# Eight-layer network, sorted experts: GpSimd does one small addition and a drain behind each scatter of a tile's results

## The chip, the cores and the metric

The kernel runs on one core of one Trainium2 chip. The metric is the device time of one execution in microseconds (us). Inputs lie in HBM when it starts, and all arithmetic of the network is in the program.

## The reference

A chain of eight layers adds to a residual of 4096 tokens by 128 channels: linear attention, a gated feed-forward, causal softmax attention, a mixture of 16 experts, a gated delta rule, a GELU feed-forward, a block that mixes attention with a state-space branch and has 8 experts inside, and a last mixture of 8 experts. Only the two mixtures of 8 experts matter here. Cut to what they compute (`x` is 4096 x 128, F is 256):

```python
# inside layer 7 (weights normalised by their sum)
probs = softmax(flat @ Wg); topp, topi = top_k(probs, 2)
out = sum over the 2 chosen e of topp_e * ((silu(flat @ W1[e]) * (flat @ W3[e])) @ W2[e])
# layer 8 (weights: softmax over the two chosen probabilities)
act_BSEF = silu(einsum('BSD,EDF->BSEF', x, kernel_gating_EDF))
up_BSEF = einsum('BSD,EDF->BSEF', x, kernel_up_EDF)
down_BSED = einsum('BSEF,EFD->BSED', act_BSEF * up_BSEF, kernel_down_EFD)
out_BSD = einsum('BSED,BSE->BSD', down_BSED, full_weights_BSE)
```

## The kernel before

The program is a row of phases. In each, every engine runs its own list of instructions, written out by hand; at a phase's end every engine drains and adds one to a semaphore (L183), and all wait until the five have done so. Nothing schedules the instructions: their order on an engine is that of the code.

Each of the two mixtures of 8 experts takes three phases. In the first, while the router's choices are made, GpSimd scatters every token's row twice, once for each chosen expert, into a table in HBM sorted by expert (`rows_m` for layer 7, `rows_f` for layer 8; `Dispatch.send`, L2639 to L2643). In layer 7 GpSimd also names the rows ahead of a batch of four scatters, with a copy and a drain (`Dispatch.name`, L2628 and L2629). In layer 8 VectorE does that copy. In the second phase, `phase_sorted_experts` (L2687), the sorted rows are worked through in `SORTED` = 2 * 32 + 7 = 71 tiles of 128 rows, each tile with one expert's weights. In the third, SyncE reads the results back from `results` in HBM by token, and VectorE adds them with their weights.

For tile j in `phase_sorted_experts`:

- SyncE loads the rows, 64.5 KB, into one of 16 buffers `xin` (`IN`), once the scatter of tile j-16 has landed. In layer 7's phase it also loads the last layer's weights in 12 pieces, one every fourth tile (`late_load`).
- TensorE transposes tile j+4, does the four gate and up matmuls of tile j (L2754) and the four halves of the down projection of tile j-3 (L2763). The projection of a tile waits until the output of the tile two before it has been read out of PSUM (`out_read`).
- ScalarE keeps the transposed tile and the expert's weights and does the Silu (L2802).
- VectorE multiplies (L2816), and copies the finished tile out of PSUM into one of four buffers `y` (`OUT`): L2825 in layer 7, L2823 in layer 8. Ahead of that copy it waits until the scatter of four tiles before has landed (`landed`, L2712).
- GpSimd scatters the tile's 128 rows of 512 bytes to `results`. This loop is the place of the change:

```python
for j in range(SORTED):
    wait(pool, "out_read", j)
    landed(pool, j - 4)
    pool.indirect_dma_start(results, ..., y[:, j % OUT, :], None).then_inc(stores[j % 4].sem, 16)
```

`Kernel.step` (L169 to L172) exists already, and is called in other phases: one addition of two columns of 128 x 1 into a third of a small array that nothing else reads, and a drain behind it. The attention phase of layer 7 calls it ahead of each pair of small operations (L1225), between scatters of `Dispatch.send`.

Of the kernel before, what the change touches and what calls it, by code (L numbers as in the profile page):

```python
# [2686 lines left out]
def phase_sorted_experts(k, d, w, results, arrive, affine=None, scale=None, beside=None, load=None, pieces=1):  # L2687
# [17 lines left out]
    def wait(eng, name, j):  # L2705

        if there(j):
            eng.wait_ge(e[name].sem, e[name].at(j))

    def landed(eng, j):  # L2710
        if there(j):
            eng.wait_ge(stores[j % 4].sem, stores[j % 4].at(j // 4))  # L2712
# [117 lines left out]
    def pool(pool):  # L2830
        for j in range(SORTED):
            wait(pool, "out_read", j)
            landed(pool, j - 4)
            pool.indirect_dma_start(results, bass.IndirectOffsetOnAxis(ap=names[:, j % IN, P:P + 1], axis=0),  # L2834
                                    y[:, j % OUT, :], None).then_inc(stores[j % 4].sem, 16)
        for j in range(SORTED - OUT, SORTED):
            landed(pool, j)

    k.add_phase(sp=sp, pe=pe, act=act, dve=dve, pool=pool)


# [397 lines left out]
```

## Time and profile before

| | |
|---|---|
| time before, median of 3 runs (lowest to highest) | 1993.42 us (1987.94 to 2000.63) |
| the profiled execution: its time, its span | 1993.0 us, 1991.2 us |
| experts of layer 7: first scatter of results to last | 1578.4 to 1694.5 us |
| experts of layer 8: first scatter of results to last | 1843.4 to 1958.1 us |
| scatters of results, GpSimd | 142, 957 ns each |
| mean TensorE clock granted over the span | 0.887 |

The profile shows one execution. Its rows give, for each engine, busy time and what ended an idle stretch; an engine's queue (POOLq for GpSimd, SPq for SyncE) holds drains, waits and DMA issues, which are not counted as busy. POOL is GpSimd, DVE is VectorE, ACT is ScalarE, PE and PEld are TensorE's matmuls and weight loads. A row DMA_INDIRECT is GpSimd's own part of a scatter; the transfer lands later. TensorE's ends are modelled. The times of runs stand 0.65% apart, and a change of less than 1% would not be told from none.

### The profile page before, as it was taken

The page shows a single profiled execution, that of the slowest core. Times are in us where ns is not written, and L with a number is a line of the kernel's source. Part 1 is how long each engine was busy: PE and PEld are TensorE (multiplying, and loading weights), DVE is VectorE, ACT ScalarE, POOL GpSimd, SP SyncE. Part 2 cuts the span into 40 slices and gives each one's busy share as a digit, 9 for nine tenths or more (in the row PEclk, how much of TensorE's full clock was granted, in tenths as well). Part 3 has the DMA queues.
Part 4 walks back from the last instruction along what each step waited for, and adds up shares of the span by engine and source line. Part 5 has one row for each costly group of instructions (what it writes and reads, how often), then busy time and mean ns, then how long its engine had stood idle before and what let it go on. Part 6 is the DMA issues. An engine that isn't in the chain of part 4 may idle for free. (4 is left out here: it accounts for less than half of the span.)

```text
span 1991.2 us, 46758 instructions
## 1 busy us (share of the span) xinstructions
PE 1569.3 (79%) x16783; PEld 1154.1 (58%) x16783; DVE 1133.8 (57%) x3048; ACT 844.6 (42%) x1634; POOL 565.8 (28%) x782
## 2 busy tenths in 40 slices
PE   5788999999488879699997866888887488343992
PEld 3645666666255656478885644555554488242882
DVE  5755677777544447446644567787784343552434
ACT  2422455565211115334432335666564476002763
POOL 4111011111111102423312211123333355384554
PEclk9989899999799998799997977899897799555996
DMA  4000222221089400000001001222220243221224
GB/s 175 1 2 12 64 56 61 56 56 45 0 271 317 132 1 1 1 4 3 3 4 65 1 1 43 65 72 71 71 79 20 64 116 86 80 68 44 78 79 145
DMA packets 84683, 124.99 MB, mean 63 GB/s; under 512 B 17328, under 2 KB 70576, under 8 KB 82928
## 3 DMA queue, kind: packets, MB, share of 16 engines
q1 hardware_dynamic: 75824, 104.30, 18.2%
q0 software_dynamic: 8640, 17.78, 2.5%
q8 instruction: 137, 2.24, 0.5%
q14 instruction: 82, 0.67, 0.1%
HBM read 67.47 MB, written 55.59 MB: 62 GB/s over the span
## 5 line engine op out<-in xcount | busy, mean ns | idle before, releaser
L1535 DVE TENSOR_REDUCE small<-ps 128x8 f32<-128x1024 f32 (+1 forms) x256 | 311.9, 1223 | 111.9 <-PE ps L1321 70.5
L1462 ACT ACTIVATE scr<-ps 128x1024 f32<-128x1024 f32 x256 | 262.0, 1023 | 220.0 <-PE ps L1296 121.2
L244 POOL TENSOR_TENSOR rstd<-vare,neghalf 128x4 f32<-128x4 f32 (+1 forms) x72 | 63.2, 878 | 572.6 <-DVE vare L223 572.4
L2834 POOL DMA_INDIRECT results<-scr x142 | 135.9, 957 | 140.2 <-DVE scr L2823 57.6
L1334 PE MATMUL ps<-scr 128*32 128x256 f32 x2048 | 168.3, 402 | 0.2 <-ACT scr L1462 0.2
L1283 PEld LDWEIGHTS ps<-scr_r 32*128 32x128 f32 x1024 | 79.7, 189 | 144.1 <-ACT scr L1462 75.7
L1283 PE MATMUL ps<-scr_r 32*128 32x256 f32 x1024 | 132.5, 336 | 29.1 <-ACT scr L1462 18.7
L2754 PE MATMUL ps<-scr 128*128 128x128 f32 x1136 | 152.8, 278 | 0.9 <-ACT scr L2781 0.9
L1314 PE MATMUL ps<-scr_r 32*128 32x256 f32 x1024 | 135.4, 346 | 10.2 <-DMA scr_r<-scr_r 5.7
L2754 PEld LDWEIGHTS ps<-scr 128*128 128x128 f32 x1136 | 141.2, 195 | 1.3 <-issue 1.3
L1919 PE MATMUL ps<-scr 64*64 64x64 f32 x4480 | 120.1, 223 | 13.6 <-DVE scr L2209 7.0
L1919 PEld LDWEIGHTS ps<-scr 64*64 64x64 f32 x4480 | 107.7, 135 | 39.6 <-ACT scr L2107 10.8
L2816 DVE TENSOR_TENSOR scr<-ps,scr 128x256 f32<-128x256 f32 x142 | 60.2, 424 | 111.3 <-ACT scr L2802 86.3
L787 ACT ACTIVATE scr<-ps 128x512 f32<-128x512 f32 x72 | 43.0, 597 | 181.9 <-PE ps L721 181.9
L171 POOL TENSOR_TENSOR neghalf<-neghalf 128x1 f32<-128x1 f32 x80 | 15.3, 192 | 341.1 <-DVE small L1542 158.5
L719 PE MATMUL ps<-XT,region 128*128 128x512 f32 (+1 forms) x144 | 78.6, 628 | 39.0 <-DVEq L183 19.6
L1289 PE MATMUL ps<-scr_r 32*128 32x256 f32 x1024 | 105.8, 282 | 0.0
L1314 PEld LDWEIGHTS ps<-scr_r 32*128 32x128 f32 x1024 | 80.9, 196 | 13.6 <-issue 5.5
L741 PEld LDWEIGHTS ps<-region,scr 128*128 128x128 f32 x576 | 71.8, 191 | 25.1 <-DVE scr L852 14.5
L2746 PE MATMUL ps<-w_const,scr 128*128 128x128 f32 x142 | 40.9, 288 | 55.5 <-DMA scr<-rows_f 29.0
L1289 PEld LDWEIGHTS ps<-scr_r 32*128 32x128 f32 x1024 | 82.8, 192 | 0.0
L741 PE MATMUL ps<-region,scr 128*128 128x128 f32 x576 | 78.5, 279 | 5.3 <-DVE scr L852 5.3
(410 smaller groups left out, 3534.4 us busy)
## 6 DMA issues: line engine op xcount, KB each, us to landing
scr_r<-scr_r SPq DMA_DIRECT2D x512, 64.0 KB
rows_m<-kinds SPq DMA_DIRECT2D x8, 2064.0 KB, 31.0
rows_f<-kinds SPq DMA_DIRECT2D x8, 2064.0 KB, 76.9
scr<-results SPq DMA_DIRECT2D x32, 256.0 KB
scr<-rows_m SPq DMA_DIRECT2D x71, 64.5 KB
scr<-rows_f SPq DMA_DIRECT2D x71, 64.5 KB
scr<-in_l3m SPq DMA_DIRECT2D x1, 3072.0 KB, 10.0
results<-scr POOLq DMA_INDIRECT x142
```

The lines of the kernel that those rows point to most:

```text
L244: pool.tensor_tensor(k.rstd[:, 0:self.J], k.vare[:, 0:self.J], k.neghalf[:, 0:self.J], ALU.pow).then_inc(self.e["rstd_ready"].sem, 1)
L719: ins = pe.matmul(ps[:, s, :], gate[:, c * P:(c + 1) * P], x, start=True, stop=True)
L741: ins = pe.matmul(ps[:, 4 + y % 2, j * P:(j + 1) * P], hT[:, c % 2, j * P:(j + 1) * P], down[:, c * P:(c + 1) * P], start=(c % per_y == 0 ...
L1283: pe.matmul(ps[:, 4 + r % 2, kt * 256:kt * 256 + 256], ka[t, par, g, kt * P:kt * P + P], qa[t, par, g, :], start=(kt == 0), stop=False, sk ...
L1289: ins = pe.matmul(ps[:, 4 + r % 2, kt * 256:kt * 256 + 256], sel[t, g % 2, kt, :], mt[t, half, :], start=False, stop=not causal, skip_grou ...
L1314: ins = pe.matmul(ps[:, 2 * x + a, qt * 256:qt * 256 + 256], qa[t, par, g, qt * P:qt * P + P], ka[t, par, g, :], start=(qt == 0), stop=not ...
L1334: ins = pe.matmul(ps[32 * r:32 * r + 32, 6, col:col + 256], Vp[:, c % 2, 4 * kt + r, at:at + 32], PT[:, g % 2, r, kt * 256:kt * 256 + 256] ...
L1462: act.activation(PT[:, g % 2, 2 * x:2 * x + 2, :], ps[:, 4:6, :], ACT.Exp).then_inc(e["prob_ready"].sem, 1)
L1535: dve.tensor_reduce(nf[:, half, 0:blocks, at:at + 2].rearrange("p q a -> p a q"), ps[:, 2 * (p % 2):2 * (p % 2) + 2, :].rearrange("p a (q ...
L1919: return pe.matmul(out, left, right, start=start, stop=stop, tile_position=pos, skip_group_check=True)
L2754: ins = pe.matmul(hidden_at(j)[:, 256 * n + P * c:256 * n + P * c + P], here[:, j % DEEP, n, P * c:P * c + P], xT[:, j % DEEP, :], start=T ...
L2834: pool.indirect_dma_start(results, bass.IndirectOffsetOnAxis(ap=names[:, j % IN, P:P + 1], axis=0), y[:, j % OUT, :], None).then_inc(store ...
```

## The change

Behind each scatter of results GpSimd now does `k.step(pool)`: the addition and the drain.

```diff
@@ phase_sorted_experts, pool
             landed(pool, j - 4)
             pool.indirect_dma_start(results, bass.IndirectOffsetOnAxis(ap=names[:, j % IN, P:P + 1], axis=0),
                                     y[:, j % OUT, :], None).then_inc(stores[j % 4].sem, 16)
+            k.step(pool)
         for j in range(SORTED - OUT, SORTED):
             landed(pool, j)
```

The function that it calls:

```python
def step(self, pool):
    pool.tensor_tensor(self.neghalf[:, 62:63], self.neghalf[:, 60:61], self.neghalf[:, 61:62], ALU.add)
    pool.drain()
```

GpSimd's instructions at the start of the experts of layer 7, before (L2642 are the last scatters of rows into the sorted table; the names in brackets are the semaphores that a row waits for; drains have no rows of their own here):

```order
L2628 COPY XT<-xn 128x4 [waits scatter_1,places]
L2642 DMA rows_m<-XT,small 33664x129 x4
L2834 DMA results<-scr 10112x128 [waits scatter_2,scatter_3,scatter_1,scatter_0,out_read,phase_end]
L2834 DMA results<-scr 10112x128 [waits out_read] x3
L2834 DMA results<-scr 10112x128 [waits scatter_0,out_read]
L2834 DMA results<-scr 10112x128 [waits scatter_1,out_read]
```

The same place now:

```order
L2834 DMA results<-scr 10112x128 [waits scatter_2,scatter_3,scatter_1,scatter_0,out_read,phase_end]
L171 TENSOR_TENSOR neghalf<-neghalf 128x1
L2834 DMA results<-scr 10112x128 [waits out_read]
L171 TENSOR_TENSOR neghalf<-neghalf 128x1
L2834 DMA results<-scr 10112x128 [waits out_read]
```

Each of the 142 scatters of the two phases has the addition behind it, the last one of a phase too, and nothing else on any engine has moved.

## Rows read from the trace of the kernel before

**Rows 1.** stretches of the two expert phases, first scatter to last

```profile
core 0: us, PE busy (x) PEld busy (x) DVE busy (x) ACT busy (x) POOL busy (x), PEclk, DMA share, GB/s
1578.40:1694.50 116.10, 102.01 (x855) 96.27 (x853) 52.03 (x170) 79.68 (x193) 66.97 (x70) 0.99 0.36 101
1843.40:1958.10 114.70, 102.11 (x855) 96.08 (x853) 45.05 (x142) 72.55 (x196) 66.99 (x71) 0.99 0.25 74
```

**Rows 2.** the scatters of results, of layer 7 and of layer 8 (ns min/median/max)

```profile
L2834 POOL DMA_INDIRECT results<-scr x71: 952/957/967, 1578.4 to 1694.5; - x71
...
L2834 POOL DMA_INDIRECT results<-scr x71: 952/957/967, 1843.4 to 1958.1; - x71
```

**Rows 3.** time line of GpSimd and VectorE, layer 8, a round of three tiles

```profile
1862.46 0.96 POOL L2834 DMA_INDIRECT results<-scr  x1 [1.44 <-DVE scr L2823]
...
1863.72 0.96 POOL L2834 DMA_INDIRECT results<-scr  x1 [0.30 <-issue]
...
1864.99 0.95 POOL L2834 DMA_INDIRECT results<-scr  x1 [0.30 <-issue]
...
1866.81 0.29 DVE L2823 COPY scr<-ps 128x128 f32<-128x128 f32 x1 [1.68 <-PE ps L2763]
...
1867.37 0.95 POOL L2834 DMA_INDIRECT results<-scr  x1 [1.43 <-DVE scr L2823]
```

**Rows 4.** the chain around the end of the experts of layer 7

```profile
1694.52 2.21 DMA results<-scr
...
1696.85 5.84 POOLq L183
1702.71 0.33 SPq L2855
```

**Rows 5.** time line of GpSimd, the addition of step, layer 7; two of its drains

```profile
1323.41 0.96 POOL L2642 DMA_INDIRECT rows_m<-XT,small  x1 [0.30 <-issue]
1325.04 0.19 POOL L171 TENSOR_TENSOR neghalf<-neghalf 128x1 f32<-128x1 f32 x1 [0.67 <-issue]
1326.00 0.24 POOL L1228 CAST scr_r<-small 128x64 fp32r<-128x64 f32 x1 [0.77 <-issue]
...
L172 POOLq DRAIN  x1: 923/923/923, 1325.0 to 1325.0; - x1
...
L172 POOLq DRAIN  x1: 2739/2739/2739, 1397.8 to 1397.8; - x1
```

**Rows 6.** two other drains at a phase's end (POOLq)

```profile
L183 POOLq DRAIN  x1: 5264/5264/5264, 1820.8 to 1820.8; - x1
...
L183 POOLq DRAIN  x1: 371/371/371, 1560.6 to 1560.6; - x1
```

**Rows 7.** time line of GpSimd, scatters, a copy and drain, layer 7

```profile
1521.67 0.96 POOL L2642 DMA_INDIRECT rows_m<-XT,small  x1 [0.30 <-issue]
1522.70 0.19 POOL L2628 COPY XT<-xn 128x4 int32<-128x4 int32 x1
1524.91 0.98 POOL L2642 DMA_INDIRECT rows_m<-XT,small  x1 [2.02 <-issue]
...
1543.09 0.96 POOL L2642 DMA_INDIRECT rows_m<-XT,small  x1 [0.30 <-issue]
1544.05 0.21 POOL L2628 COPY XT<-xn 128x4 int32<-128x4 int32 x1
1546.38 0.98 POOL L2642 DMA_INDIRECT rows_m<-XT,small  x1 [2.12 <-issue]
```

**Rows 8.** the drains behind those two copies (POOLq)

```profile
L2629 POOLq DRAIN  x1: 1487/1487/1487, 1522.7 to 1522.7; - x1
...
L2629 POOLq DRAIN  x1: 2812/2812/2812, 1542.8 to 1542.8; - x1
```

**Rows 9.** the page, 40 equal slices: TensorE busy tenths, its clock in tenths

```profile
PE   5788999999488879699997866888887488343992
...
PEclk9989899999799998799997977899897799555996
```

## The prediction

> **What bounds the kernel now.** I read the stretches first. In the two expert phases the program is close to TensorE's pace: from the first scatter of results to the last TensorE is busy 102.0 of 116.1 us in layer 7 and 102.1 of 114.7 us in layer 8, at a granted clock of 0.99 [rows 1]. That is 102.1 / 71 = 1.44 us of matmuls a tile, against 116.1 / 70 = 1.66 and 114.7 / 70 = 1.64 us from scatter to scatter [rows 2]. GpSimd is busy 67 us of each, 0.957 us a scatter.
>
> Then the time line, to see how much room GpSimd has. Its scatters start in groups of three, 1.26 us apart (1862.46, 1863.72, 1864.99), and then it waits 1.43 us for VectorE's copy of the next tile, which began at 1866.81 and itself waited for TensorE; the next group begins at 1867.37 [rows 3]. So three tiles take 4.91 us, of which GpSimd needs 3 * 1.26 = 3.78. It has 1.13 us of room in three tiles, 0.38 us a tile. What is added behind a scatter is free up to 0.38 us and is on the path that ends the phase above it, 142 times.
>
> The end of the phase is the other place. The last transfer of results lands 2.21 us after its scatter began; then GpSimd's closing drain takes 5.84 us, and only behind it does the next phase begin, with SyncE's load at 1702.71 [rows 4]. The chain has the same row at the end of layer 8's experts, so there are two.
>
> **What the change adds.** 142 additions of 0.19 us [rows 5], and 142 drains. The addition alone would be hidden. What a drain costs is the question, and it is not one number. Three kinds stand in the trace.
>
> A drain with nothing to wait for but many scatters since the last drain: 5264 ns where 64 had gone by, 371 ns with 4 [rows 6], 5836 ns with 71 [rows 4]. (5264 - 371) / 60 = 0.082 us a scatter and (5836 - 5264) / 7 = 0.082 us: the drain does 0.082 us of bookkeeping for each scatter since the last drain. All of this is due at some time; done tile by tile, it leaves the phase's end.
>
> A drain that comes soon after a scatter. At 1521.67 a scatter of rows begins, a copy follows at 1522.70, its drain takes 1487 ns from 1522.7 [rows 7, 8] and so ends at 1524.16, 2.49 us after the scatter began. The second one has its last scatter at 1543.09 and ends at 1542.83 + 2.81 = 1545.64, 2.55 us after it. With `step` itself the scatter is at 1323.41, the addition at 1325.04 and the drain of 923 ns ends at 1325.92: 2.51 us [rows 5]. The starts of these drains differ by up to a microsecond and their ends do not. They end where the transfer has landed (2.21 us, [rows 4]) and some 0.3 us have gone by. I take it that **the drain waits for the scatter's transfer**.
>
> A scatter behind such a drain. From 1521.67 to 1524.91 is 3.24 us, from 1543.09 to 1546.38 is 3.29 us [rows 7]: scatter, one small operation, drain, scatter, which is what the changed loop does for every tile. The next scatter begins 0.74 to 0.75 us after the drain's end, where two scatters without a drain have 0.30 us between them [rows 3]. I take the middle, **3.27 us a tile**. The operation is a copy there and an addition here, both 0.19 us.
>
> So GpSimd's 1.26 us a tile becomes 3.27, far above TensorE's 1.64, and GpSimd sets the pace of both phases. What is late next doesn't matter: VectorE's copy of a tile waits for the scatter of four tiles before, which the drain has already waited for, and TensorE stops on `out_read` until a buffer is free.
>
> **The sum.**
> - Layer 7: 70 steps from the first scatter to the last, 70 * 3.27 = 228.9 us in place of 116.1: +112.8.
> - Layer 8: 228.9 in place of 114.7: +114.2.
> - Late transfers. A drain of 2739 ns in place of 923 [rows 5] shows what it costs when a scatter's transfer is held up by other transfers: 1.8 us, and it now goes straight into the pace. In layer 7's phase 12 pieces of the last layer's weights come in. None held up to all 12 held up is 0 to 22 us; I take 6, since a piece's transfer and a scatter's rarely meet at 3.27 us a tile.
> - Closing drains. From the last scatter's start to the end of the closing drain was 1696.85 + 5.84 - 1694.52 = 8.17 us. Now the last `step`'s drain ends at 2.5 and the closing one has no scatter left: at most the 0.37 us of [rows 6], so 2.9. 2 * -5.2 = -10.4, with -11 and 0 (if the bookkeeping is done at the end all the same) as its ends.
>
> +112.8 + 114.2 + 6 - 10.4 = +222.6 us on the profiled execution's 1993.0 us: 2215.6, say **2216 us**. The median of the runs shown, 1993.42, is 0.4 us from the profiled one, so no correction. The times shown lie 0.65% apart; less than 1% would not be told from no change.
>
> **TensorE's clock** doesn't alter this. With tiles 3.27 us apart it is busy 44% of the time and the clock may fall to the lower of its two levels: in the slices with TensorE at three or four tenths the granted clock is 0.5 [rows 9]. At half speed its 1.44 us are 2.88, still below 3.27.
>
> **Rivals.**
> - *The next scatter's preparation overlaps the drain.* Then the gap behind a drain is 0.30 and not 0.75, 2.80 us a tile: 2 * 70 * 2.80 = 392 in place of 230.8, +161.2 - 10.4 + 6 = +157, 2150 us. Against it: both pairs in [rows 7] have 0.75. For it: there GpSimd had to take up four new scatters, here always the same one. 10%.
> - *The drain doesn't wait for the transfer* when nothing behind it does. Then a tile is addition at 1.03 us (the copy's place at 1522.70), 0.46 for operation and drain, 0.75 to the next scatter: 2.24 us, 313.6 - 230.8 - 10.4 = +72, 2065 us. Against it speak the three ends at 2.5 us. 5%.
> - *Hidden, and a little faster.* If drain and addition run while the scatter's tail does, GpSimd needs 1.26 + 0.19 + 0.08 = 1.53 us a tile, under the 1.64; nothing is lost in the phases and the two closing drains give 10.4 us back: 1983 us. It decides at 0.38 us a tile of added time. For it: scatters start every 1.26 us while each lands only after 2.21. Against it: with a drain between them the trace has 3.24. The Trainium skill (GPSIMD Engine Reference, 2.1 Instruction dispatch) says that the completion of one instruction on this engine gates what waits for its semaphore and does not hold back the engine's next one. By that rule alone the time would be this rival's; the trace agrees for scatters without a drain between them. 2%.
> - *TensorE falls behind at the lower clock.* Its 2.88 us are busy time alone. If a tile's output then comes only when GpSimd stands waiting, the 0.75 us behind a drain adds to it, 3.63: 2 * 70 * 0.36 = +50, 2266 us. Against it: a TensorE with no room is busy, and gets the higher clock [rows 1]. 7%.
> - *VectorE holds the scatters' descriptors up.* While VectorE runs an operation of the costly kind GpSimd couldn't write them, and since every landing is now on the path, each tile would be later by one copy of 0.29 us [rows 3]: 142 * 0.29 = +41, 2257 us. Against it: the 142 scatters take 952 to 967 ns whatever VectorE does [rows 2]. The Trainium skill (SBUF — State Buffer, SBUF: two separate sides) says that GpSimd is locked out of the port pair it shares with VectorE while that runs in a two-port mode, and that a transfer issued from GpSimd then starves. 6%.
>
> **How the numbers follow.** My forecast has the other 70%: between 3.20 and 3.35 us a tile and the ends of the two last terms it runs from 2199 to 2253, with 2216 as its value. The range goes down to the first rival and up past the last two: 2145 to 2270, which leaves out the second and third and a tail of each. Faster by over 1%: 0.01. Within 1%, the hidden case: 0.03. Slower: 0.96.
>
> **What the profile after would show.** The step right: scatters of results in both phases evenly 3.2 to 3.3 us apart, no groups of three; 142 rows of L171 between them, each drain ending 2.5 us after its scatter's start; TensorE busy less than half at full clock; closing drains (L183) below 0.4 us in place of 5.84; phases of 229 to 240 us from first scatter to last. GpSimd's idle time in front of a scatter ends with "issue", and VectorE's copies wait for nothing of TensorE's. Wrong would be drains under 0.5 us that start right behind the scatter, or gaps of 0.30 us behind them. What I can't see from here is how long a transfer to `results` takes when it is the only one in flight.

## The result, and the profile after

The changed kernel takes 2214.18 us (median of 10 runs, 2208.72 to 2223.89) where the kernel before takes 1993.86 (10 runs, 1985.34 to 2002.45). The ratio is 1.1105 with a 95% interval of 1.1078 to 1.1132: 11% slower, 220.3 us.

The profiled execution of the changed kernel took 2218.39 us, its span is 2216.6 us. First the two expert phases by the view of stretches, from the first scatter of results to the last, and the scatters of each phase (minimum/median/maximum ns, first and last start):

```profile
core 0: us, PE busy (x) PEld busy (x) DVE busy (x) ACT busy (x) POOL busy (x), PEclk, DMA share, GB/s
1582.40:1817.90 235.50, 134.95 (x855) 117.62 (x854) 51.11 (x170) 86.17 (x193) 82.82 (x141) 0.83 0.17 50
1960.30:2188.70 228.40, 121.83 (x855) 105.95 (x853) 43.64 (x142) 77.55 (x196) 82.81 (x141) 0.90 0.13 38
```

```profile
L2834 POOL DMA_INDIRECT results<-scr x71: 957/982/991, 1582.4 to 1817.9; - x71
...
L2834 POOL DMA_INDIRECT results<-scr x71: 960/982/991, 1960.3 to 2188.7; - x71
```

They answer to [rows 1] and [rows 2]. The phases are 235.5 and 228.4 us long where they were 116.1 and 114.7, so +119.4 and +113.7 us. The scatter's own time has hardly moved, 982 ns for 957. TensorE is busy 135.0 and 121.8 us of them, at a granted clock of 0.83 and 0.90 instead of 0.99.

Where the time goes shows in the time line of GpSimd (second fence: of VectorE), at a place in layer 8 with one ordinary tile and one that isn't. The third fence has the two drains that begin at 1979.3 and 1982.3 (ns):

```profile
1979.45 0.98 POOL L2834 DMA_INDIRECT results<-scr  x1 [1.86 <-DVE scr L2823]
1980.47 0.20 POOL L171 TENSOR_TENSOR neghalf<-neghalf 128x1 f32<-128x1 f32 x1
1982.53 0.98 POOL L2834 DMA_INDIRECT results<-scr  x1 [1.86 <-DVE scr L2823]
1983.55 0.20 POOL L171 TENSOR_TENSOR neghalf<-neghalf 128x1 f32<-128x1 f32 x1
1987.49 0.98 POOL L2834 DMA_INDIRECT results<-scr  x1 [3.75 <-DVE scr L2823]
```

```profile
1981.79 0.29 DVE L2823 COPY scr<-ps 128x128 f32<-128x128 f32 x1 [2.46 <-DMA results<-scr]
...
1986.75 0.29 DVE L2823 COPY scr<-ps 128x128 f32<-128x128 f32 x1 [4.34 <-DMA results<-scr]
```

```profile
L172 POOLq DRAIN  x1: 2502/2502/2502, 1979.3 to 1979.3; - x1
...
L172 POOLq DRAIN  x1: 4387/4387/4387, 1982.3 to 1982.3; - x1
```

An ordinary tile takes 1982.53 - 1979.45 = 3.08 us. The addition begins 1.02 us after the scatter. The drain's record runs from 1979.26, 0.19 us before the scatter itself, for 2.502 us, so it ends at 1981.76, 2.31 us after the scatter began. VectorE's copy beside it waits for "DMA results<-scr" and begins at 1981.79: the landing that it waits for and the end of GpSimd's drain fall together. They do so in the next tile as well, where both are late: the drain takes 4.387 us and ends at about 1986.7, the copy begins at 1986.75, and the tile takes 4.96 us. The trace also holds the updates of each scatter's semaphore, and by them it is so every time: each of the 142 drains ends 0.07 to 0.08 us behind the last update, whether its scatter landed after 2.2 us or after 4.3. "DVE scr L2823" as what ended GpSimd's idle time names only the last semaphore that came; the scatter's result had been ready for three tiles.

The chain at the end of layer 7's experts answers to [rows 4]:

```profile
1820.37 0.06 POOLq L183
...
1820.45 0.33 SPq L2856
```

The closing drain is 0.06 us where it was 5.84, and SyncE's load begins 2.6 us behind the last scatter (1817.9) instead of 8.2. Twice that is -11.2 us. So 119.4 + 113.7 - 11.2 = 221.9 of the span's 225.4 us are found. The other 3.5 lie in phases that the change doesn't touch: the first scatter of layer 7 began at 1578.4 before and at 1582.4 here, which is 4.0, and the phases behind it give 0.5 back. That start moves by itself: in the profiled executions of the ten kernels it lies between 1573.0 (e8) and 1584.8 (e6).

### The profile page after: what moved, and what is told of

It reads as the page before. It is cut to its first block and busy times, and to the rows that moved or that the text cites. A ratio compares the mean times of both kernels' runs of the same rounds, so it can differ in the third digit from the quotient of the medians.

```text
span 2216.6 us, 47042 instructions
## 1 busy us (share of the span) xinstructions
PE 1623.9 (73%) x16783; PEld 1188.7 (54%) x16783; DVE 1131.2 (51%) x3048; ACT 855.9 (39%) x1634; POOL 596.6 (27%) x924
## 3 DMA queue, kind: packets, MB, share of 16 engines
q8 instruction: 137, 2.24, 0.5%
## 5 line engine op out<-in xcount | busy, mean ns | idle before, releaser
L2754 PE MATMUL ps<-scr 128*128 128x128 f32 x1136 | 170.1, 299 | 1.2 <-ACT scr L2781 1.2
L2754 PEld LDWEIGHTS ps<-scr 128*128 128x128 f32 x1136 | 158.1, 215 | 1.5 <-issue 1.5
L1283 PEld LDWEIGHTS ps<-scr_r 32*128 32x128 f32 x1024 | 79.8, 189 | 143.7 <-ACT scr L1462 74.8
L171 POOL TENSOR_TENSOR neghalf<-neghalf 128x1 f32<-128x1 f32 x222 | 43.8, 197 | 346.0 <-DVE small L1542 158.6
L2802 ACT ACTIVATE scr<-ps 128x256 f32<-128x256 f32 x142 | 54.5, 384 | 212.4 <-PE ps L2754 208.9
L2763 PE MATMUL ps<-scr 128*128 x284 | 59.5, 341 | 86.6 <-DVE scr L2825 85.8
L2763 PE MATMUL ps<-region,scr 128*128 x284 | 54.7, 319 | 92.6 <-DVE scr L2823 90.6
L2825 DVE TENSOR_TENSOR scr<-ps,w_l3a 128x128 f32<-128x128 f32 x71 | 20.6, 291 | 173.2 <-DMA results<-scr 173.2
L2823 DVE COPY scr<-ps 128x128 f32<-128x128 f32 x71 | 20.6, 291 | 171.3 <-DMA results<-scr 171.3
L2763 PEld LDWEIGHTS ps<-scr 128*128 128x128 f32 x284 | 45.1, 226 | 104.1 <-issue 104.0
```

The lines of the kernel that those rows point to most:

```text
L1283: pe.matmul(ps[:, 4 + r % 2, kt * 256:kt * 256 + 256], ka[t, par, g, kt * P:kt * P + P], qa[t, par, g, :], start=(kt == 0), stop=False, sk ...
L2754: ins = pe.matmul(hidden_at(j)[:, 256 * n + P * c:256 * n + P * c + P], here[:, j % DEEP, n, P * c:P * c + P], xT[:, j % DEEP, :], start=T ...
L2763: ins = pe.matmul(out_at(j), hT[:, j % DEEP, P * c:P * c + P], down[:, bass.ds(at + P * c, P)], start=(c == 0), stop=(c == 1))
```

## The experiments

The traces leave three questions. Is it the drain or the addition? Does the drain itself cost something, or only the wait for the transfer? And what are the 0.75 us behind it? All times below are medians, with ratios to the kernel before on the same chip; there it took 1995.71 us beside the first four and 1996.89 us beside the others. "Phases" are the lengths of the two expert phases from first to last scatter in the profiled execution of each.

| kernel | time, us | ratio (95%) | phases, us | usual us a tile |
|---|---|---|---|---|
| before | 1993.86 | 1 | 116.1, 114.7 | 1.26 in groups of three, mean 1.65 |
| changed | 2214.18 | 1.1105 (1.1078 to 1.1132) | 235.5, 228.4 | 3.08 |
| e1 addition only | 1999.09 | 1.0025 (1.0004 to 1.0046) | 117.3, 116.8 | 1.38 in groups |
| e2 drain only | 2214.40 | 1.1081 (1.1044 to 1.1117) | 231.9, 225.1 | 3.06 |
| e3 wait for the landing, no drain | 2210.93 | 1.1085 (1.1063 to 1.1107) | 229.5, 219.6 | 2.96 |
| e4 every fourth tile | 2014.23 | 1.0100 (1.0066 to 1.0134) | 129.7, 129.8 | |
| e5 as e3, waits in the other order | 2152.18 | 1.0775 (1.0729 to 1.0822) | 203.5, 187.3 | 2.48 |
| e6 landing of two before | 2016.42 | 1.0087 (1.0062 to 1.0111) | 128.7, 122.6 | |
| e7 closing drains moved | 1982.11 | 0.9913 (0.9880 to 0.9946) | 118.4, 115.4 | as before |
| e8 every sixteenth tile | 1999.95 | 1.0012 (0.9989 to 1.0034) | 121.6, 121.5 | |

**e1, the addition alone.**

```diff
             pool.indirect_dma_start(results, ...)
+            if j:
+                pool.wait_ge(e["added"].sem, e["added"].at(j - 1))
+            pool.tensor_tensor(k.neghalf[:, 62:63], k.neghalf[:, 60:61], k.neghalf[:, 61:62],
+                               ALU.add).then_inc(e["added"].sem, 1)
```

> The addition alone behind each of the 142 scatters, without the drain (it increments a semaphore of its own, and the next addition waits for that, which is long satisfied). Theory 1, the drain's wait for the transfer is the cost: the addition fits in GpSimd's room, a tile takes it 0.96 + 0.04 + 0.20 + 0.20 = 1.40 us, under TensorE's 1.64; 1993 us, within 1% of before, closing drains still 5.84 us. Theory 2, an operation behind a scatter is what costs, since GpSimd has to take up the next scatter anew: over 2.2 us a tile, 2070 us or more.

Measured: 1.0025. GpSimd's time line in layer 8:

```profile
1861.85 0.99 POOL L2834 DMA_INDIRECT results<-scr  x1 [0.16 <-issue]
1862.86 0.21 POOL L2838 TENSOR_TENSOR neghalf<-neghalf 128x1 f32<-128x1 f32 x1
1863.23 0.99 POOL L2834 DMA_INDIRECT results<-scr  x1 [0.16 <-issue]
1864.25 0.20 POOL L2838 TENSOR_TENSOR neghalf<-neghalf 128x1 f32<-128x1 f32 x1
1865.38 0.98 POOL L2834 DMA_INDIRECT results<-scr  x1 [0.93 <-DVE scr L2823]
```

Scatter, addition and the next scatter take 1.38 us, and between two groups GpSimd still waits 0.93 us for a result. The addition is hidden but for some 3 us (phases of 117.3 and 116.8 us for 116.1 and 114.7); theory 2 is out.

**e2, the drain alone.**

```diff
             pool.indirect_dma_start(results, ...)
+            pool.drain()
```

> The drain alone behind each scatter, without the addition. Theory 1: the addition lay inside the drain's wait, so nothing changes against the changed kernel: a tile 3.0 to 3.1 us, 2205 to 2220 us. Theory 2: near the kernel before, 1983 to 1995 us.

Measured: 2214.40 us, as the changed kernel and inside the 2205 to 2220 expected. The whole cost is with the drain.

**e3, a wait for the landing and no drain.**

```diff
             wait(pool, "out_read", j)
-            landed(pool, j - 4)
+            landed(pool, j - 1)
             pool.indirect_dma_start(results, ...)
```

> No addition and no drain; GpSimd waits by semaphore for the landing of the scatter just before, where it waited for that of four before. It splits the 3.08 us that a tile takes in the changed kernel into the transfer itself (2.2 us) and what the drain adds. Theory 1 with the 0.75 us behind a drain being GpSimd's taking up of a new instruction after any long stop: 2.2 + 0.75 = 2.95 us a tile, 140 * 2.95 = 413 in place of 230.8, 2175 us. If a wait is left faster than a drain, as the 0.30 between scatters suggests: 2.5 us a tile, 2113 us. Closing drains stay 5.84 us in both.

Measured: 2210.93 us. The chain of this kernel in layer 8:

```profile
1978.07 2.21 DMA results<-scr
1980.29 0.03 issue
1980.31 0.02 DVEq L2712
1980.33 0.04 issue
1980.38 0.30 DVE scr L2823
1980.68 0.35 issue
1981.03 3.25 DMA results<-scr
```

A landing after 2.21 us, and the next scatter 0.74 us behind it; 2.96 us a tile, as theory 1 has it. Its 2175 us were 36 too low all the same: the phases are 449 us together and not 140 * 2.95 = 413, since some landings are late, like the one of 3.25 us above. The Trainium skill (DMA: Bandwidth & Descriptors, Anatomy of one DMA — SWDGE (gpsimd) path) fits 2.0 us plus bytes / 436e3 to a transfer issued from this engine, most of it the receipt from the target memory; for 64 KB that is an estimate of 2.15 us, and the trace agrees with its 2.21. No run here shows what share of it the receipt is.

With nothing but a semaphore's wait for the landing the kernel loses as much as with the drain. The drain's own share is 3.06 - 2.96 = 0.10 us a tile, 14 us, of which the short closing drains give 11 back; that leaves 3 us, and the medians of e2 and e3 are 3.5 us apart. The phases of the two profiled executions differ by less than the 14 (457.0 and 449.1 us), so this agreement is not to be leaned on. (The chain goes by way of VectorE's copy, which the same landing releases. e5 shows that the scatter doesn't wait for it.)

**e4, every fourth tile.**

```diff
             pool.indirect_dma_start(results, ...)
+            if j % 4 == 3:
+                k.step(pool)
```

> Addition and drain behind every fourth scatter, 34 in all. Theory 1 with GpSimd's room in three tiles: four tiles take it 3 * 1.26 + 3.08 = 6.86 us where TensorE needs 4 * 1.64 = 6.56, so 0.3 us in four tiles, +10 us over both phases, and the two closing drains give 10 us back: 1990 to 2005 us. Rival, each drain costs what it costs when it stands behind every scatter (3.27 - 1.64 = 1.6 us): +55 - 10, 2040 us.

Measured: 1.0100, 2014 us, above the 1990 to 2005 of theory 1 and further from the rival's 2040. GpSimd's time line:

```profile
1863.80 0.98 POOL L2834 DMA_INDIRECT results<-scr  x1 [2.73 <-DVE scr L2823]
1865.08 0.95 POOL L2834 DMA_INDIRECT results<-scr  x1 [0.30 <-issue]
1866.34 0.96 POOL L2834 DMA_INDIRECT results<-scr  x1 [0.30 <-issue]
1867.61 0.96 POOL L2834 DMA_INDIRECT results<-scr  x1 [0.30 <-issue]
1868.59 0.20 POOL L171 TENSOR_TENSOR neghalf<-neghalf 128x1 f32<-128x1 f32 x1
1870.98 0.98 POOL L2834 DMA_INDIRECT results<-scr  x1 [2.18 <-DVE scr L2823]
...
1874.79 0.96 POOL L2834 DMA_INDIRECT results<-scr  x1 [0.30 <-issue]
...
1877.97 0.98 POOL L2834 DMA_INDIRECT results<-scr  x1 [2.00 <-DVE scr L2823]
```

The fourth scatter to the next is 3.37 us here and 3.18 in the round after; the expectation took 3.08, the price of a drain with one scatter since the last one. A dozen of the 34 such steps are 3.18 to 3.21 us, the others are later, and their mean is 3.43. The closing drain took 0.289 us. The three tiles without a drain have no room left to make it up: 7.18 us for four (1863.80 to 1870.98), where TensorE's pace was 4 * 1.64 = 6.56.

**e5, the two waits in the other order.**

```diff
-            wait(pool, "out_read", j)
-            landed(pool, j - 4)
+            landed(pool, j - 1)
+            wait(pool, "out_read", j)
             pool.indirect_dma_start(results, ...)
```

> As e3_wait_landed, with the two waits ahead of a scatter in the other order: first the landing of the scatter just before, then out_read, so that the wait for the landing stands on an instruction of its own less far ahead of the scatter or on the scatter's other side. e3 took 2.96 us a tile: 2.24 to the landing and 0.72 from there to the next scatter, where the kernel before has 0.26 between a wait's end and the scatter. Theory 3, the half microsecond is the preparation of the next scatter, which stands behind a separate wait and ahead of the last wait written: now the wait for the landing is not the last written but the first, out_read is, and whichever of the two the scatter carries itself decides: 2.24 + 0.26 = 2.5 us a tile, 2146 us, if it is the landing, and 2.96 us, 2210 us, if it is out_read. Theory 4, GpSimd restarts slowly after any stop: 2.96 us, 2210 us, in either order.

Measured: 2152.18 us, near the 2146 of theory 3, and 58.8 us less than e3 by exchanging two lines. The chain:

```profile
1980.35 0.96 POOL results L2834
1981.31 1.29 issue
1982.60 0.02 POOLq L2708
1982.62 0.22 issue
1982.84 0.96 POOL results L2834
```

Here the queue's own wait is L2708, `out_read`; the landing is carried by the scatter's instruction. In e3 and in the kernel before it is the other way round, with L2712 in the queue. In each of them the wait that is written first is the one that the scatter carries. When the carried wait is the one that ends last, the scatter starts 0.24 us behind the queue's row (1982.60 to 1982.84); when the separate wait ends last it starts 0.72 us behind that row, and 0.76 behind a drain. The row stands some 0.03 us behind the landing in both, in e5 too, where `out_read` had been met long before: it marks when the last of the two waits ended, whichever that was. So half a microsecond depends on the order of the two waits, and theory 4 falls: it is not a slow restart after any stop. That this half microsecond is preparation of the scatter, which begins once the separate wait is met and in the kernel before runs beside the last scatter, is theory 3; the times fit it, but no row shows the preparation itself. The tile is 2.48 us. So 59 of the 215 us that e3 loses hang on this order. Whether the exchange would save as much behind the drain of the changed kernel was not tried.

**e6, two scatters in flight.** The edit of e3 with `j - 2`.

> GpSimd waits for the landing of the scatter two before. Theory 1, what costs is that only one scatter is in flight: with two in flight 2.96 us are shared by two tiles, 1.48 us a tile, under TensorE's 1.64, and the time is that of the kernel before within 1%: 1985 to 2010 us. Theory 4, each wait on a landing costs a slow restart of 0.72: 0.96 + 0.72 = 1.68 us a tile on top of any wait, 2010 to 2060 us.

Measured: 1.0087, 2016.42 us. Of the 215 us that one scatter in flight costs (e3), two in flight leave 20. The time lies outside the 1985 to 2010 of theory 1 and inside the 2010 to 2060 of theory 4, so this run does not speak against theory 4; e5 does. Two tiles share 3.1 to 3.5 us,

```profile
1879.34 0.96 POOL L2834 DMA_INDIRECT results<-scr  x1 [1.21 <-issue]
1880.60 0.96 POOL L2834 DMA_INDIRECT results<-scr  x1 [0.30 <-issue]
1882.81 0.96 POOL L2834 DMA_INDIRECT results<-scr  x1 [1.24 <-issue]
1884.07 0.96 POOL L2834 DMA_INDIRECT results<-scr  x1 [0.30 <-issue]
1885.95 0.96 POOL L2834 DMA_INDIRECT results<-scr  x1 [0.92 <-DMA results<-scr]
```

where TensorE's pace was 2 * 1.64 = 3.28, which leaves GpSimd hardly any room. A late landing is then paid at least in part: GpSimd waits for one ahead of 11 scatters, 15.4 us in all.

**e7, the closing drains moved.** GpSimd signals a phase's end without a drain in the two expert phases and in the one between them, and drains at the start of its next phase. The waits for the last landings stay.

```diff
             if n < len(self.phases) - 1:
-                eng.drain().then_inc(self.phase_end, 1)
+                if name == "pool" and "undrained" in ph:
+                    eng.sem_inc(self.phase_end, 1)
+                else:
+                    eng.drain().then_inc(self.phase_end, 1)
...
                 eng.wait_ge(self.phase_end, 5 * (n + 1))
+                if name == "pool" and "undrained" in ph:
+                    eng.drain()
```

> The kernel before, with GpSimd's closing drain of three phases (both expert phases, and the one between them) left out at the phase's end and done at the start of its next phase instead, where GpSimd has 8 to 25 us without work. Theory 5, these drains of 5.84, 5.26 and 5.84 us are bookkeeping of 0.082 us for each scatter and only their place costs: -16.9 us, ratio 0.9915, 1977 us. Rival, the next phase's first use of GpSimd waits for it and gives it back: no change.

Measured: 0.9913 (0.9880 to 0.9946), faster than both kernels: 14.8 us less than the kernel before, where 16.9 were expected. The chain at the end of layer 7's experts, GpSimd's time line there, and the three moved drains:

```profile
1699.05 2.21 DMA results<-scr
...
1701.37 0.05 POOLq L184
1701.44 0.33 SPq L2860
```

```profile
1709.37 1.04 POOL L249 TENSOR_TENSOR rstd<-vare,neghalf 128x4 f32<-128x4 f32 x1 [9.37 <-DVE vare L228]
```

```profile
L192 POOLq DRAIN  x3: 5264/5836/5836, 1701.5 to 1953.1; - x3
```

The drains are as long as before, 5.26 and 5.84 us. GpSimd's first work in the next phase begins at 1709.37, two microseconds behind the drain's end at 1707.3, because it waits for VectorE. SyncE's load begins 2.39 us after the last scatter where it was 8.19. What costs in a closing drain is that everyone waits for it.

**e8, every sixteenth tile.** As e4 with `j % 16 == 15`.

> Addition and drain behind every sixteenth scatter, eight in all. A drain here ends about 2.3 + 16 * 0.08 = 3.6 us after its scatter began, the next scatter 0.75 later; that is 3.1 us more than without, and GpSimd's room of 0.38 us a tile makes it up in 8 of the 16 tiles, while four buffers of results cover 4 * 1.64 = 6.6 us. Theory 1 with room: nothing lost, closing drains down to 0.6 us, -10.4, 1983 us, ratio 0.995. Rival, each is paid in full: 8 * 3.1 - 10.4 = +14, 2008 us.

Measured: 1.0012 (0.9989 to 1.0034). The closing drains fell to what was expected,

```profile
L183 POOLq DRAIN  x3: 616/616/5264, 1696.9 to 1961.2; - x3
```

but the phases are 5.5 and 6.8 us longer, so the 10 us gained are given back in the phases. A drain with 16 scatters since the last one costs less than the expectation took:

```profile
1862.59 0.96 POOL L2834 DMA_INDIRECT results<-scr  x1 [0.30 <-issue]
...
1866.28 0.98 POOL L2834 DMA_INDIRECT results<-scr  x1 [2.50 <-DVE scr L2823]
```

Its step is 3.69 us, 2.43 more than the usual 1.26 and not 3.1. The eight steps with a drain are 21 us longer than eight without, and 12 of these remain. Neither reading was right: somewhat under half of each drain is hidden.

## Why the prediction was right, and where it missed

- **GpSimd has 0.38 us of room a tile.** Not contradicted, and tried only in part: e1 adds 0.12 us a tile and costs 0.25%. The full 0.38 was not tried by itself.
- **The drain waits for the scatter's transfer.** Held. Drain ends and landings fall together in the trace after, in the ordinary tile and in the late one, and e3 replaces the drain by a wait for the landing and takes the same time. The rival of a drain that doesn't wait (2065 us), the hidden one (1983 us) and the one with an overlapped preparation (2150 us) are out. That last one is what e5 is like, with a semaphore's wait for the drain. That e5's 2152 us are near its 2150 is chance: a tile is 2.48 us there and not 2.80, and late landings fill the difference. (The starts of the three drains that the prediction compares differ by 1.9 us, counted from their scatters, and not by up to one; that only helps its reading.)
- **3.27 us a tile.** Missed for the ordinary tile, which is 3.08. The pairs in [rows 7] that gave 3.24 and 3.29 have four scatters since the drain before, the changed loop has one. I had worked out a price for each scatter's bookkeeping two paragraphs earlier and not taken it off. That price, 0.082 us, would not have fitted either, as it is that of a drain with nothing to wait for. By the semaphore updates in the traces a drain that waits ends 0.07 us behind the landing with one scatter since the last drain, 0.20 with four (e4 and [rows 7]) and 0.69 with 16 (e8), which is 0.04 us for each further one. So 0.13 of the 0.19 us is bookkeeping, and most of the rest is that the two scatters in [rows 7] landed after 2.28 and 2.35 us where 2.24 is usual here. Over 140 tiles the term is 140 * 0.19 = 27 us too large.
- **6 us for late transfers.** Missed on the other side. The mean tile is 235.5 / 70 = 3.36 and 228.4 / 70 = 3.26 us, so late ones cost 70 * 0.28 + 70 * 0.18 = 33 us. Layer 8, where no weights come in, has them too, and I gave it none. For the weights themselves the 6 us were about right, by two errors: a piece and a scatter do not rarely meet, since SyncE issues eleven of the twelve pieces some 0.25 us ahead of a scatter, and every one of those eleven lands late; but each lands after 2.8 to 3.0 us instead of 2.24, so it costs 0.7 us and not 1.8, some 7 us in all. One of them, with the wait for its landing:

```profile
1651.56 0.43 SPq L3095 DMA_DIRECT2D region<-in_l3f  x1
...
1651.81 0.98 POOL L2834 DMA_INDIRECT results<-scr  x1 [1.87 <-DVE scr L2825]
...
1654.88 0.29 DVE L2825 TENSOR_TENSOR scr<-ps,w_l3a 128x128 f32<-128x128 f32 x1 [2.93 <-DMA results<-scr]
```

The other 26 us or so are late transfers that the prediction had no term for; the last section has what goes with them. The two misses are of one size, 27 us too many and 27 too few, and so the sum came out: +119.4 and +113.7 us against 118.8 and 114.2. That 2216 lies 2 us from the measured time is luck; either miss alone would have put it 27 us off.
- **Closing drains, -10.4.** Measured -11.2: they are 0.06 us long, not 0.37, since the last `step` has done the bookkeeping already.
- **TensorE's clock.** It did fall, to 0.83 and 0.90, and TensorE stayed below GpSimd's pace as worked out: 135.0 us busy of 235.5. The rival of 2266 us is out.
- **VectorE holding up descriptors** (2257 us). The scatters take 957 to 991 ns and an ordinary one has the drain's end at 2.31 us every time. Out.
- **What the profile would show.** Even spacing without groups: yes, at 3.08 and not 3.2 to 3.3. Drains ending at 2.5: 2.3. Phases of 229 to 240 us: 235.5 and 228.4. TensorE busy less than half at full clock: no, 57% and 53% at a lower one. GpSimd's idle time ending with "issue": no, the profile puts it down to VectorE's copy, for the reason given with the time line above. VectorE's copies wait for landings and not for TensorE: yes.

## What to carry to other kernels

A drain behind a scatter of GpSimd makes the engine stand until that scatter has landed: look for how many transfers are in flight, not for how long the drain was elsewhere. Here one in flight costs 11% and two 0.9%, against the kernel before with its up to four. Of two waits ahead of a scatter, look in the trace which one the scatter carries, and let that be the one that ends last; here it was the one written first (e5). And put a drain with a long list of scatters behind it where the engine has nothing to do.

## What the runs showed of the hardware that I had not expected

- GpSimd's scatter starts 0.24 us behind the queue's row where the wait that ends last is carried by the scatter itself, and 0.72 us behind it where that wait is the separate one (e5, e3). The order of two waits in the code decided which, and 58.8 us.
- With nothing to wait for, GpSimd's drain costs 0.082 us for each scatter since the last drain: 0.289 us with 3 (e4), 0.616 with 7 (e8), 5.264 with 64, 5.836 with 71 [rows 4, 6], and the last two also where e7 puts them. Where a scatter is still under way, only half of that shows: from the landing to the drain's end each further scatter adds 0.04 us (e4, e8).
- Some transfers are late where nothing else is going on. In layer 8 of the changed kernel the late tile at 1982.53 has a transfer (queue 8) in the same stretch, and so has one at 2009.6; the two rows of the DMA queues are of 1980 to 1986 and of 2008 to 2014 us (packets, MB, share of 16 engines):

```profile
q8 instruction: 1, 0.02, 1.5%
...
q8 instruction: 1, 0.02, 1.1%
```

In layer 8 of the changed kernel 11 of the first 70 scatters landed later than 2.5 us, by up to 2 us, and every one of the 11 had a transfer of an instruction queue (8 or 14) between its start and its landing; of the 59 others 9 had one. In layer 7 it is 11 of the 21 late ones, and the other ten go with pieces of the weights. A kernel that has one scatter in flight pays for each. That the two belong together was seen in the trace and not tried.
